# One of eight mov_lo tiles of each convolution made by VectorE instead of GpSimd

**Profiler page.** The page is one execution under the profiler, slowest core; times in us unless marked ns, Lnnn a source line. Parts: engine busy times, 40 slices in busy tenths (PEclk is TensorE's granted clock), DMA queues, the critical chain, the costliest instruction groups (busy, mean ns, idle before and its releaser), DMA issues.

```text
span 810.5 us, 11770 instructions
## 1 busy us (share of the span) xinstructions
PE 754.6 (93%) x3712; PEld 616.7 (76%) x3712; DVE 561.7 (69%) x1284; ACT 510.0 (63%) x1273; POOL 578.7 (71%) x452
## 2 busy tenths in 40 slices
PE   4958779999899999999899999999989999999997
PEld 3746668887688788888687788888778878888885
DVE  5756556778878666586968766676887856666654
ACT  6743546576785666577777555567677656565562
POOL 1206378893847789897464879988383888989986
PEclk9978999999999999999999999999999999999999
DMA  9980200004553360002643433000453320000001
GB/s 341 337 313 17 115 0 1 1 2 155 164 175 104 105 234 1 1 1 55 216 146 130 157 111 122 1 1 1 159 205 131 107 102 27 0 1 2 1 1 52
DMA packets 34254, 76.91 MB, mean 95 GB/s; under 512 B 1296, under 2 KB 17680, under 8 KB 34192
## 3 DMA queue, kind: packets, MB, share of 16 engines
q1 hardware_dynamic: 34192, 76.16, 27.1%
HBM read 71.96 MB, written 4.19 MB: 94 GB/s over the span
## 4 chain that ended last, share of the span: by engine, by line
PE 71%; DVE 12%; ACT 10%; issue 5%; POOL 1%; DMA 1%; ACTq 0%; DVEq 0%; POOLq 0%
PE gram L374 27%; PE ysum L396 22%; PE ysum L405 11%; PE stage L421 8%; PE stage L423 4%; DVE ew L479 2%; ACT mov_hi L642 2%; ACT squares L726 2%; ACT val L660 2%; DVE mov_lo L488 2%; ACT h_sb L660 1%; DVE x_sb L543 1%; DVE pair L512 1%; ACT yt L693 1%; DVE val L589 1%
## 5 line engine op out<-in xcount | busy, mean ns | idle before, releaser
L764 POOL TENSOR_TENSOR mov_lo<-ew,mov_hi 128x512 fp32r<-128x512 f32 x384 | 489.7, 1309 | 176.5 <-ACT mov_hi L642 161.0
L479 DVE SCALAR_TENSOR_TENSOR ew<-gram,rnorm,adjt_sb 128x512 f32<-128x512 f32 x384 | 267.6, 743 | 121.5 <-PE gram L374 105.6
L642 ACT ACTIVATE mov_hi<-ew 128x512 fp32r<-128x512 f32 x384 | 225.1, 629 | 186.3 <-DVE ew L479 117.7
L396 PE MATMUL ysum<-mov_hi,sta_hi 128*128 128x512 f32 x512 | 173.6, 410 | 12.1 <-POOL sta_lo L776 6.5
L396 PE MATMUL ysum<-mov_hi,sta_lo 128*128 128x512 f32 x512 | 164.4, 392 | 0.0
L405 PE MATMUL ysum<-mov_lo,sta_hi 128*128 128x512 f32 x512 | 160.5, 395 | 3.8 <-DVE mov_lo L488 2.5
L374 PE MATMUL gram<-ht_lo,ht_hi 128*128 128x512 f32 x384 | 127.2, 392 | 0.0
L374 PE MATMUL gram<-ht_hi,ht_lo 128*128 128x512 f32 x384 | 124.3, 395 | 2.2 <-DVE ew L479 1.7
L374 PE MATMUL gram<-ht_hi 128*128 128x512 f32 x384 | 123.4, 393 | 0.0
L405 PEld LDWEIGHTS ysum<-mov_lo,sta_hi 128*128 128x128 f32 x512 | 95.3, 188 | 32.7 <-DVE mov_lo L488 6.9
L396 PEld LDWEIGHTS ysum<-mov_hi,sta_hi 128*128 128x128 f32 x512 | 90.7, 189 | 36.4 <-issue 22.3
(11 more groups left out here) (43 smaller groups left out, 636.0 us busy)
## 6 DMA issues: line engine op xcount, KB each, us to landing
adj_sb<-in_adj SPq DMA_DIRECT2D x32, 1024.0 KB, 5.2
adjt_sb<-in_adj_t SPq DMA_DIRECT2D x32, 1024.0 KB, 4.9
x_sb<-in_x SPq DMA_DIRECT2D x8, 512.0 KB, 6.3
out<-x_sb SPq DMA_DIRECT2D x8, 512.0 KB, 3.2
cst<-in_consts SPq DMA_DIRECT2D x1, 640.0 KB, 5.0
```

The costliest lines, as they stand in the source:

```text
L396: mm = nc.tensor.matmul(ysum[:, part], sta[:, q * P:(q + 1) * P], mov_hi[:, s % RING_HI, part], start=(q == 0 and sta is hi), stop=False)
L479: nc.vector.scalar_tensor_tensor(out=ew[:, c % RING_EW, cols], in0=gram[:, c % 2, cols], scalar=rnorm[plan.cos_index[f, g] % 4][:, q:q + 1 ...
L642: nc.scalar.activation(mov_hi[:, s % RING_HI, cols], ew[:, c % RING_EW, cols], ACT.Copy)\
L764: nc.gpsimd.tensor_tensor(mov_lo[:, s % RING_LO, cols], ew[:, c % RING_EW, cols], mov_hi[:, s % RING_HI, cols].bitcast(F32), ALU.subtract)\
```

**Starting point.**

| | before |
|---|---|
| time, median of three | 812.39 us |
| the profiled execution: time, span | 812.34 us, 810.5 us |
| TensorE matmul busy, whole span | 754.6 us (93%) |
| TensorE matmul busy, 0 to 120 us | 85.2 us |
| TensorE matmul busy, 120 to 760 us | 625.0 us of 640 us |
| VectorE, ScalarE, GpSimd busy | 561.7, 510.0, 578.7 us |
| chain that ended last, share of TensorE, VectorE, ScalarE, GpSimd | 71%, 12%, 10%, 1% |

**Task.**

```python
h = jnp.maximum(_layernorm(x), 0.0)
degree = adj.sum(axis=-1)[:, :, None]
s = jnp.einsum('bid,bij->bjd', h, adj) / degree
x = x + relu(jnp.concatenate([h, s], -1) @ W.T + b)
h = jnp.maximum(_layernorm(x), 0.0)
for i, (W, b) in enumerate(params):          # three convolutions
    h = h @ W + b
    nh = h / jnp.maximum(jnp.linalg.norm(h, axis=-1, keepdims=True), EPS)
    ew = adj * jnp.einsum('bij,bkj->bik', nh, nh)
    h = jnp.einsum('bpq,bqc->bpc', ew, h)
    if i < 2: h = relu(h)
x = x + h
```

**Modification.** For the slot with index 4 of each convolution (`MIDDLE`), `mov_lo` is made by VectorE in one instruction of 128x1024, read from the `ew` ring, and GpSimd skips it; the other seven tiles stay with GpSimd. The waits that count `mov_lo` instructions follow from `lo_on_dve`; the wait of the adjacency loads, which counted VectorE's `mov_lo` instructions, now counts through `adj_last`.

```diff
-RING_HI, RING_LO, RING_EW, ADJ_PAIRS = 3, 3, 3, 3
+RING_HI, RING_LO, RING_EW, ADJ_PAIRS, MIDDLE = 3, 3, 3, 3, 4
...
         def lo_on_dve(s):
-            return not is_cos(s)
+            return not is_cos(s) or s % NT == MIDDLE
...
+        def adj_last(k):
+
+            return NT * plan.pos[plan.sums[k // HT]] + 2 * (k % HT) + 1
...
                     if k >= ADJ_PAIRS:
-                        sp.wait_ge(lo_dve, 2 * (k - ADJ_PAIRS) + 2)
+                        sp.wait_ge(lo_dve, lows(adj_last(k - ADJ_PAIRS), True) + 1)
...
                 if s >= RING_LO:
                     dve.wait_ge(item_done, s - RING_LO + 1)
-                nc.vector.tensor_tensor(mov_lo[:, s % RING_LO, :], adj_tile(s),
+                src = ew[:, cos_item(s) % RING_EW, :] if is_cos(s) else adj_tile(s)
+                nc.vector.tensor_tensor(mov_lo[:, s % RING_LO, :], src,
                                         mov_hi[:, s % RING_HI, :].bitcast(F32), ALU.subtract).then_inc(lo_dve, 1)
```

**After the run.** Run time went up by 1.7%.

The kernel with the change takes 826.21 us (median of four runs, 825.32 to 827.57), beside 812.11 us before (median of four too): a ratio of 1.0171, 95% interval 1.014 to 1.0202. The prediction was 815 us, 809 to 820 us.

A forecast was written before the change was run, and what follows sets the result against it. The prediction took TensorE to bound the kernel where the change acts. Four places at 1.3 us, partly hidden, gave about +4 us and GpSimd's relief -1.5 us: 812.4 + 2.5 = 815 us, range 809 to 820 us.

The forecast's parts named there:

- What bounds the kernel: Between 120 and 760 us TensorE's matmuls fill all but some 15 us; its waits come from short phase-boundary chains, not GpSimd.
- Where the cost falls: Between the ew of tiles 5 and 6, before rstd and nbias: three places after 120 us, one or two earlier.
- The price of one place: Where VectorE runs ew straight into rstd and nbias, the new instruction adds 1.3 us each time; four places give 5 us.
- Some of it will hide: Of the 5 us from four places ahead of the normalisation, reordering hides some, leaving about +4 us.
- a gain of 1 to 2 us from a lighter GpSimd: Over the run, VectorE and ScalarE wait less for a free ring buffer; entered in the sum as -1.5 us.
- 63 us: GpSimd's mov_lo work falls by this much: 24 tiles, each two halves of about 1.31 us.
- The other side: ScalarE's mov_hi runs ahead; boundary waits shrink a fifth of a microsecond in 24 convolutions: 807.5 us; over 0.5% faster: 0.13.
- the insertion costs nothing: Away from the places ahead of rstd and nbias, VectorE has about one slot in hand, so the new instruction adds 0 us.

**Why the prediction was wrong.**

**What bounds the kernel: right.** The prediction held that TensorE fills its time past 120 us but for short chains at phase boundaries, and that GpSimd isn't among them. With 17 of the 24 tiles moved, all but those next to a normalisation, the kernel took 810.55 us beside 811.09 us, a ratio of 0.9999 (0.9984 to 1.0013): work taken off GpSimd is worth nothing that these runs can tell.

**Where the cost falls: right.** The prediction put it where VectorE goes from `ew` straight to `rstd` and `nbias` of the next batch, with ScalarE's val and TensorE waiting behind. The phases named (near 268, 461 and 650 us) are the ones that grew: by 2.0, 4.7 and 4.0 us. With the instruction in these three phases alone the kernel took 821.03 us beside 811.09 us; with the instruction in the same phases one slot later, behind `nbias`, 811.89 us. This is the main cause of the 14.1 us: one 1.2 us instruction ahead of a chain without slack, three times, which alone brings 9.9 us.

**The price of one place: the step that failed.** The prediction charged each such place with the instruction's own length, "1.3 us is added to it each time". This term was mis-sized: a place cost 2.0 us before any effect on the clock, and 4.0 to 4.7 us with it. Three parts make it up.

- The instruction itself moved the chain by 1.13 us, as its start and the next one's show. This is the only term that the prediction had, and it was about right.
- Being 1.13 us later, the chain met GpSimd at another moment. GpSimd makes each tile of mov_lo in two halves of 1.3 us. `pair`, a VectorE instruction of eight numbers a partition with two inputs in SBUF, had come at the change from one half to the next and taken 0.17 us; now it came into the middle of a half and lasted until that one ended, 0.98 us. That is 0.81 us more. Together with the first part it makes the 1.94 us by which `nbias` started later. When GpSimd's halves near it were cut to 32 columns, `pair` took 0.17 us again and `nbias` fell from 0.76 to 0.23 us. The first of the three phases, at full clock with and without the cut, then lost 0.64 us instead of 2.00 us, and the whole kernel 9.0 us instead of 14.1 us, though part of that is the clock, which fell in one place and not in two. A sign of this stood in the rows of the kernel before: `nbias`, eight numbers a partition, at 0.71 us.
- TensorE's wait for val grew from 0.3 to 2.3 us. In two of the three phases its granted clock then dropped, to 0.54 in one stretch of 5 us and 0.66 in the other, and pairs of matmuls took 1.05 instead of 0.63 us. The prediction had no term for it. These two phases lost 2.7 and 2.0 us more than the third one. It isn't tied to a phase: with the three tiles alone, the first and the third had it. What decides in which place the clock falls stays open.

**Hiding and relief: wrong.** "Some of it will hide" and a gain of 1 to 2 us from a lighter GpSimd were set against the cost; neither showed. GpSimd's own work on mov_lo fell by 51 us and not by 63 us, since the mean of the halves that were left rose from 1309 to 1338 ns. The other side, a shrinking of every convolution's boundary, didn't occur: no phase past the third became shorter by more than 0.2 us.

**A smaller place that was missed.** That elsewhere "the insertion costs nothing" held for 17 tiles, but not for the third convolutions of batches 0, 2 and 4. They carry such a normalisation too, and lost 0.53 us each; with their tiles back on GpSimd they lost nothing. There the instruction itself fitted into a wait of VectorE, but `pair` collided with a half of GpSimd's and took 0.95 instead of 0.20 us, `nbias` came 0.77 us later, and TensorE waited 0.33 us amid its matmuls on val, which it had run without a gap. This is read from the timelines; no run took the collision alone away in these places. Up to 140 us the kernel after was 1.2 us late, but the kernel with three tiles moved, none of them there, was 1.35 us early, so that share stays open.

In all: 6 us from three places, 4.7 us from the clock behind two of them, 1.6 us from the three smaller ones, and 1.2 us in the first 140 us, which make 13.5 us of the 13.7 us between the spans.

**What to carry to other kernels.**

Moving work to an engine with idle time is judged by the instruction that comes right behind it in that engine's order: here 17 such moves cost nothing, and three of 1.2 us, ahead of a chain without slack, cost 10 us together. Where small two-input VectorE instructions lie on a critical chain, look at what GpSimd is running at that moment, since shifting the chain by 1 us can decide whether they wait for a GpSimd instruction to end: here 0.98 against 0.17 us. A gap on TensorE that grows by 2 us can cost more than 2 us, by the lower clock behind it: here 4.0 and 4.7 us in two places, 2.0 us in the third.

**What the runs showed of the hardware.**

- A VectorE instruction of 8 numbers a partition with two inputs in SBUF took 0.17 or 0.98 us, and its end then fell together with that of GpSimd's running half of mov_lo; ones with a single input took 0.17 to 0.20 us inside such halves. The other way round, a half of GpSimd that came while VectorE's mov_lo was running took 2.06 instead of 1.29 us.
- The granted clock fell behind gaps of 2.3 us in front of val, with another of 0.7 to 0.9 us soon after, in two of three places in the kernel after, and in two of three with the three tiles alone; it fell behind smaller gaps too, 0.93 and 0.91 us, in one of three places of the kernel with GpSimd's tiles cut short. The Trainium skill, "TensorE: Matmul & The Clock Gate", section "What's actually happening", has the clock go to half when the engine has been idle and come back once it is busy; the 0.54 of this trace (470 to 475 us), and the 1.00 of the next 5 us, agree.
